# Graph attention: 28 scans of a chunk merged into three, state layout on ScalarE, eight picking turns and 32 gathers in place of seven and 36

## The edit

`PICKS` goes from 7 to 8, so 32 columns are picked and 32 gathered. Each tile that is scanned gets one more column per row (`SLOTS` = 65): in column 0 stands what is carried in from the chunk before, with a factor of 0 (`kept`, `ratio`) or an offset of -1e30 (`fence`, `r`), which ends the row before it. So one scan runs over all rows of 65 columns laid end to end: 260 elements for the own score, 260 for the maximum, 1300 for the sums, in place of 4, 4 and 20 scans of 64. ScalarE now lays out `kept` and `fence` for the next chunk (`borders_of`), writes the exponentials of `r` five times over (`ratio`), and copies the sums and the maximum into the layout of the states (`states`, after three one-hots); VectorE's copy of the maximum, its fence and two multiplications by `keep` go, one addition of the fence and two or three copies of four to twenty carried elements come. GpSimd's buffers are free at `summed`, right after the sums, and SyncE loads four turns more ahead of each store of states.

```diff
--- before.py
+++ after.py
@@ -2479,7 +2479,7 @@
 NEAR = 4
 FAR = TILES // NEAR
 PICK_COLS = 4
-PICKS = 7
+PICKS = 8
 TURNED = PICKS * PICK_COLS
 ASKED = RUN - TURNED
 ST = HD * (EX + 2)
@@ -2892,13 +2892,17 @@
             sb = lambda name, shape, dt=F32: t.sb("g_" + name, shape, dt, ctx=ctx)
             g = sb("g", [P, GB, RUN, TB])
             g0 = sb("g0", [P, TB])
-            fence = sb("fence", [P, RUN])
-            own_score = sb("own_score", [P, 2, HD, RUN])
-            e = sb("e", [P, HD, RUN])
-            a = sb("a", [P, HD, RUN])
-            m = sb("m", [P, 2, HD, RUN + 1])
-            r = sb("r", [P, HD, RUN])
-            vals = sb("vals", [P, HD, EX, RUN])
+            SLOTS, HF = RUN + 1, EX + 1
+            kept = sb("kept", [P, 2, HD, SLOTS])
+            fence = sb("fence", [P, 2, HD, SLOTS])
+            own_score = sb("own_score", [P, 2, HD, SLOTS])
+            e = sb("e", [P, HD, SLOTS])
+            a = sb("a", [P, HD, SLOTS])
+            m = sb("m", [P, 2, HD, SLOTS])
+            r = sb("r", [P, HD, SLOTS])
+            ratio = sb("ratio", [P, HD, HF, SLOTS])
+            vals = sb("vals", [P, HD, HF, SLOTS])
+            scanned = sb("scanned", [P, 2, HD, HF, SLOTS])
             st = sb("st", [P, 2, RUN, HD, EX + 2])
             near = sb("near", [P, LR, WIDE], F16)
             hot = sb("hot", [P, HB, NEAR, WIDE], BF16)
@@ -2908,9 +2912,9 @@
             mask = sb("mask", [P, TURNED, FAR])
             prod = sb("prod", [P, PICK_COLS, HD * EX, FAR])
             part = sb("part", [P, TURNED, HD * EX])
-            names = ["own", "em", "ee_ready", "st_ready", "even_kept", "odd_kept", "hot_near", "hot_far", "apart_done", "picked_out", "chosen", "table_split", "pool_first0", "pool_row0", "pool_row1", "pool_row2"]
+            names = ["own", "em", "ee_ready", "st_ready", "summed", "borders", "even_kept", "odd_kept", "hot_near", "hot_far", "apart_done", "picked_out", "chosen", "table_split", "pool_first0", "pool_row0", "pool_row1", "pool_row2"]
             names += [f"near_in{n}" for n in range(LR)]
-            with t.stage(*names) as (block, own, em, ee_ready, st_ready, even_sent, odd_sent, hot_v, hot_a, apart_done, picked, chosen, table_split, first_in, *rest):
+            with t.stage(*names) as (block, own, em, ee_ready, st_ready, summed, borders, even_sent, odd_sent, hot_v, hot_a, apart_done, picked, chosen, table_split, first_in, *rest):
                 gathered, near_in = rest[0:GB], rest[GB:]
                 state_sent = (even_sent, odd_sent)
 
@@ -2923,7 +2927,7 @@
                                 sp.wait_ge(hot_a, n - LR + 1)
                             sp.dma_start(near[:, n % LR, :], d["near"][n * WIDE:(n + 1) * WIDE].unsqueeze(0).broadcast_to([P, WIDE])).then_inc(near_in[n % LR], 16)
 
-                    ahead = lambda c: min(PICKS * (c + 1) + LR - 1, TURNS)
+                    ahead = lambda c: min(PICKS * (c + 1) + LR + 3, TURNS)
                     near_to(0, ahead(-1))
                     for c in range(CHUNKS_E):
                         near_to(ahead(c - 1), ahead(c))
@@ -2937,7 +2941,7 @@
                     p.indirect_dma_start(out=g0[:], out_offset=None, in_=d["table"], in_offset=bass.IndirectOffsetOnAxis(ap=first[:, 0:1], axis=0)).then_inc(first_in, 16)
                     for c in range(CHUNKS_E):
                         if c >= GB:
-                            p.wait_ge(st_ready, c - GB + 1)
+                            p.wait_ge(summed, c - GB + 1)
                         for j in range(ASKED):
                             at = c * RUN + j + 1
                             p.indirect_dma_start(out=g[:, c % GB, j, :], out_offset=None, in_=d["table"], in_offset=bass.IndirectOffsetOnAxis(ap=el[:, at, 0:1], axis=0)).then_inc(gathered[c % GB], 16)
@@ -2976,15 +2980,38 @@
                             last = act.activation(hot[:, n % HB, 2 + k, :], apart[:, k], ACT.Relu, scale=-1.0, bias=1.0)
                         last.then_inc(hot_a, 1)
 
+                    def borders_of(c):
+                        now = slice(c * RUN, (c + 1) * RUN)
+                        each = lambda x: x[:, now].unsqueeze(1).broadcast_to([P, HD, RUN])
+                        act.activation(kept[:, c % 2, :, 1:SLOTS], each(keep), ACT.Copy)
+                        act.activation(fence[:, c % 2, :, 1:SLOTS], each(flag), ACT.Copy, scale=NEG).then_inc(borders, 1)
+
+                    def exponents(c):
+                        act.wait_ge(em, c + 1)
+                        act.activation(ratio[:], r[:].unsqueeze(2).broadcast_to([P, HD, HF, SLOTS]), ACT.Exp).then_inc(ee_ready, 1)
+                        act.activation(vals[:, :, EX, 1:SLOTS], e[:, :, 1:SLOTS], ACT.Exp).then_inc(ee_ready, 1)
+
+                    def states(c):
+                        act.wait_ge(summed, c + 1)
+                        if c >= 2:
+                            act.wait_ge(state_sent[c % 2], 16 * (c // 2))
+                        by_head = st[:, c % 2].rearrange("p j h f -> p h f j")
+                        act.activation(by_head[:, :, 0:HF, :], scanned[:, c % 2, :, :, 1:SLOTS], ACT.Copy)
+                        act.activation(by_head[:, :, HF, :], m[:, c % 2, :, 1:SLOTS], ACT.Copy).then_inc(st_ready, 1)
+
+                    borders_of(0)
                     for n in range(LEAD):
                         hot_far(n)
                     for c in range(-1, CHUNKS_E):
                         if c >= 0:
-                            act.wait_ge(em, c + 1)
-                            act.activation(r[:], r[:], ACT.Exp).then_inc(ee_ready, 1)
-                            act.activation(e[:], e[:], ACT.Exp).then_inc(ee_ready, 1)
-                        for n in range(PICKS * (c + 1) + LEAD, min(PICKS * (c + 2) + LEAD, TURNS)):
+                            exponents(c)
+                        if c + 1 < CHUNKS_E and c >= 0:
+                            borders_of(c + 1)
+                        for i, n in enumerate(range(PICKS * (c + 1) + LEAD, min(PICKS * (c + 2) + LEAD, TURNS))):
+                            if i == 3 and c >= 0:
+                                states(c)
                             hot_far(n)
+                    states(CHUNKS_E - 1)
 
                 @block.vector
                 def _(v):
@@ -3040,6 +3067,12 @@
                     v.sem_inc(table_split, 1)
                     for n in range(LEAD):
                         hot_near(n)
+                    for k in range(2):
+                        v.memset(kept[:, k, :, 0:1], 0.0)
+                        v.memset(fence[:, k, :, 0:1], NEG)
+                    v.memset(r[:, :, 0:1], NEG)
+                    v.memset(e[:, :, 0:1], NEG)
+                    q.link(v.memset(vals[:, :, :, 0:1], 0.0))
                     mask_of(0)
                     for i in range(PICKS):
                         choose(0, i)
@@ -3047,52 +3080,42 @@
                     for c in range(CHUNKS_E):
                         k, was = c % 2, 1 - c % 2
                         now = slice(c * RUN, (c + 1) * RUN)
-                        gn, mk, sk, own_k = g[:, c % GB], m[:, k], st[:, k], own_score[:, k]
+                        gn, mk, own_k, sk = g[:, c % GB], m[:, k], own_score[:, k], scanned[:, k]
                         each = lambda x: x[:, now].unsqueeze(1).broadcast_to([P, HD, RUN])
-                        q.link(v.tensor_scalar(fence[:], flag[:, now], NEG, None, ALU.mult))
+                        along = lambda x: x.rearrange("p h j -> p (h j)")
                         if c == 0:
                             v.wait_ge(first_in, 16)
                         v.wait_ge(gathered[c % GB], 16 * ASKED * (c // GB + 1))
-                        q.link(v.tensor_tensor(a[:], gn[:, :, 20:24].rearrange("p j h -> p h j"), each(flag), ALU.mult))
-                        for h in range(HD):
-                            before = g0[:, 20 + h:21 + h] if c == 0 else own_score[:, was, h, RUN - 1:RUN]
-                            last = v.tensor_tensor_scan(own_k[:, h, :], keep[:, now], a[:, h, :], before, ALU.mult, ALU.add)
-                        q.link(last)
-                        q.link(v.tensor_tensor(e[:], own_k, gn[:, :, 16:20].rearrange("p j h -> p h j"), ALU.add))
-                        q.link(v.scalar_tensor_tensor(e[:], e[:], 0.2, e[:], ALU.mult, ALU.max))
-                        for h in range(HD):
-                            before = NEG if c == 0 else m[:, was, h, RUN:RUN + 1]
-                            last = v.tensor_tensor_scan(mk[:, h, 1:RUN + 1], fence[:], e[:, h, :], before, ALU.add, ALU.max)
-                        q.link(last)
-                        q.link(v.tensor_copy(mk[:, :, 0:1], mk[:, :, 1:2] if c == 0 else m[:, was, :, RUN:RUN + 1]))
-                        q.link(v.tensor_tensor(r[:], mk[:, :, 0:RUN], mk[:, :, 1:RUN + 1], ALU.subtract))
-                        q.link(v.tensor_tensor(r[:], r[:], each(keep), ALU.mult))
```

(40 more changed lines are left out.)

## The program it belongs to

```python
h = (x_flat @ W_gat).reshape(M, HEADS, NUM_EXPERTS)     # M = 8192, 4 heads of 4
a_src = (h * att_src).sum(-1)
a_dst = (h * att_dst).sum(-1)
e = leaky_relu(a_src[src] + a_dst[dst], negative_slope=0.2)
e_max = segment_max(e, dst, num_segments=M)
ee = exp(e - e_max[dst])
denom = segment_sum(ee, dst, num_segments=M)
alpha = ee / (denom[dst] + 1e-16)
msg = h[src] * alpha[:, :, None]
agg = segment_sum(msg, dst, num_segments=M).reshape(M, HEADS * NUM_EXPERTS) + b_gat
```

## The kernel as it stood

| what | value |
|---|---|
| time before, median of 3 runs | 10064.79 us (10056.81 to 10068.84) |
| span of the profiled execution | 10048.4 us |
| TensorE (PE) busy | 8145.5 us (81%) |
| VectorE (DVE) busy | 7005.4 us (70%) |
| GpSimd (POOL) busy | 5541.9 us (55%) |
| ScalarE (ACT) busy | 4663.9 us (46%) |
| first and last matmul of the picking (L2960) | 8057.6 and 9614.9 us |
| first and last gather of the table (L2943) | 8048.0 and 9578.7 us |
| in 8300 to 9300 us: PE, DVE, POOL, ACT busy | 845.67, 829.12, 763.04, 378.04 us |
| in 8300 to 9300 us: granted TensorE clock | 0.93 of full |

### One profiled run, no edit

One profiled execution on the slowest core, in us unless ns is written; L12 is line 12 of the kernel. 1 busy time (PEld: TensorE's weight loads), 2 busy tenths in 40 slices (PEclk: granted clock), 3 DMA queues, 4 the chain that ended last, 5 costly groups with the idle time before them and its releaser, 6 DMA issues. The chain is left out here.

```text
span 10048.4 us, 187067 instructions
## 1 busy us (share of the span) xinstructions
PE 8145.5 (81%) x76884; PEld 4885.9 (49%) x76884; DVE 7005.4 (70%) x10524; ACT 4663.9 (46%) x10721; POOL 5541.9 (55%) x5545
## 2 busy tenths in 40 slices
PE   4899899999999998477788888887767688888837
PEld 2666566656666665222222222223332577777732
DVE  7898888740000677678999999995454578888852
ACT  5333444444444434233677877784333333333322
POOL 0077777777777000174566666676243077777740
PEclk7999899989998999588899999997667589999966
DMA  5000100010001000100000000000100022222210
GB/s 182 22 24 25 58 27 25 26 38 23 23 23 37 31 24 4 35 2 1 3 2 2 2 2 2 2 2 1 1 1 1 13 44 45 51 45 45 46 51 9
DMA packets 275177, 251.33 MB, mean 25 GB/s; under 512 B 204433, under 2 KB 258449, under 8 KB 268628
## 3 DMA queue, kind: packets, MB, share of 16 engines
q1 hardware_dynamic: 97012, 219.26, 6.7%
q0 software_dynamic: 177312, 20.11, 3.4%
HBM read 178.16 MB, written 60.82 MB: 24 GB/s over the span
## 5 line engine op out<-in xcount | busy, mean ns | idle before, releaser
L2507 POOL DMA_INDIRECT sorted<-by_row_rows,r_pos x2112 | 2086.7, 988 | 2170.6 <-ACT e_xt L1354 1096.2
L2661 POOL DMA_INDIRECT sorted<-r_rows,r_pos x2112 | 2142.8, 1015 | 1153.2 <-issue 642.7
L2180 DVE TENSOR_TENSOR a_top<-bank,a_k 128x2048 f32<-128x2048 f32 x896 | 1972.5, 2278 | 8.5 <-ACT a_qs L2235 6.9
L2960 PE MATMUL bank<-g_parts,g_hot 128*128 128x256 bf16 x11088 | 1326.2, 286 | 250.0 <-issue 136.1
L2943 POOL DMA_INDIRECT g_g<-table,g_el x1188 | 1169.9, 985 | 362.3 <-issue 362.3
L2960 PEld LDWEIGHTS bank<-g_parts,g_hot 128*128 128x128 bf16 x11088 | 1133.0, 103 | 443.0 <-issue 144.1
L2382 PE MATMUL bank<-a_top,sc_pick_row 128*32 128x512 f32 x7168 | 953.2, 616 | 307.0 <-DVE a_top L2180 291.4
L2622 DVE TENSOR_TENSOR_SCAN r_work<-r_hit,r_base 128x528 f32<-128x528 bf16 (+4 forms) x1028 | 1072.8, 1044 | 33.6
L615 PE MATMUL bank<-f_space,f_proj 128*128 128x512 f32 x2048 | 988.3, 610 | 90.7 <-ACT f_space L752 82.5
L847 DVE TENSOR_TENSOR f_qa<-f_qa,bank 128x512 f32<-128x512 f32 x128 | 82.2, 684 | 1354.5 <-PE bank L624 1141.1
L2228 ACT ACTIVATE a_over<-a_k,a_qs 128x64 f32<-128x64 f32 x4096 | 1021.4, 337 | 0.0
(11 more groups left out here) (587 smaller groups left out, 11825.1 us busy)
## 6 DMA issues: line engine op xcount, KB each, us to landing
f_wm<-folded SPq DMA_DIRECT2D x16, 4608.0 KB
sorted<-r_rows,r_pos POOLq DMA_INDIRECT x2112
sorted<-by_row_rows,r_pos POOLq DMA_INDIRECT x2112, 2.1
g_near<-near SPq DMA_DIRECT2D x231, 128.0 KB
states<-g_st SPq DMA_DIRECT2D x33, 768.0 KB, 4.0
g_g<-table,g_el POOLq DMA_INDIRECT x1188
fp_raw<-t_modes SPq DMA_DIRECT2D x4, 2304.0 KB, 15.4
folded<-fp_turned SPq DMA_DIRECT2D x16, 576.0 KB, 9.3
```

What stands on the lines that cost most here:

```text
L2180: v.tensor_tensor(top[:, n % RD].rearrange("p q (h s) -> p q h s", s=S), q, kk, ALU.max).then_inc(top_done, 1)
L2507: p.indirect_dma_start(out=self.dst, out_offset=bass.IndirectOffsetOnAxis(ap=self.idx[:, k:k + 1], axis=0), in_=self.rows[:, k, :], in_off ...
L2661: p.indirect_dma_start(out=self.dst, out_offset=bass.IndirectOffsetOnAxis(ap=self.pos[:, at:at + 1], axis=0), in_=self.rows[:, part % 2, a ...
L2960: last = pe.matmul(out, hot[:, n % HB, k, j * P:(j + 1) * P], parts[:, k, s].rearrange("p f i -> p (f i)"), start=(k == 0 and s == 0), sto ...
```

## Timing with the edit

About level: a run takes 0.5% more time than it did.

The changed kernel took 10106.38 us (median of 7 runs, 10093.17 to 10127.79), the kernel before 10056.81 us beside it (7 runs, 10030.09 to 10073.25): a ratio of 1.005, 95% interval 1.0035 to 1.0065. It is slower by about 50 us. The span of the profiled execution is 10108.9 us.

A forecast was written before the change was run, and what follows sets the result against it. TensorE was taken to set the scan stage's pace, at 48.9 us a chunk against 47.7. 32 periods gave +40 us, the first chunk's extra turn +5, the end -2: about 10,110 us, range 10,050 to 10,150.

The forecast's parts named there:

- TensorE's turns and stops make the period: Scan stage, each chunk: TensorE sets the pace, 8 x 5.24 + 5.2 + 1.8 = 48.9 us, against 47.7 before.
- 1.8 us lost behind it: TensorE after an idle gap: about 1.8 us lost in the matmuls behind it, 48 matmuls taking 7.07 us against 5.24.
- The end of the stage: End of the scan stage: -2 us in the sum, beside +40 for 32 periods and +5 for the first chunk.
- the second stop goes and the first grows: TensorE's idle gaps in each chunk: the second vanishes, saving 3.0 + 1.8 us; the first goes from 4.32 to 5.2 us.
- 1 us sooner and 1.7 us longer: First gap: VectorE reaches ScalarE's exponentials about 1 us sooner, ScalarE needs about 1.7 us more before the one-hot.
- ScalarE's work ahead of the one-hot ends the stop: TensorE's first gap: ends when ScalarE, after its exponentials (estimated 1.5 us for 1300 elements) and two border copies, makes the one-hot.
- gathers held nothing up and only get cheaper: Gathers in each chunk's loop: they get cheaper with the change and held nothing up before; no size given.

## Review

### Why the prediction was right, and what it did not see

The main cause: an eighth picking turn adds 5.24 us to TensorE in each of 33 chunks, in a loop whose pace TensorE sets, and the merged scans and ScalarE's layout give back only about 4 us of it. With the eighth turn alone the kernel took 1.85% longer, at 52.7 us a chunk against 47.5; with the rest of the change beside it the period is 48.7 us, and the time 0.5% longer (ratio 1.005, 1.0035 to 1.0065). The rest of the change alone, with seven turns and 36 gathers, was no gain either: 0.44% longer, at 49.3 us a chunk, and there GpSimd's gathers set the pace (last point below).

Point by point:

- *That TensorE's turns and stops make the period.* Right. Predicted were 8 x 5.24 us, one stop of 5.2 and 1.8 us lost behind it, 48.9 us; measured 41.9 + 4.72 + 2.0 = 48.67 us. The time forecast was 10,110 us, measured 10,106 us. Part of that closeness is luck. The periods forecast for before and after, 47.7 and 48.9 us, were both 0.2 us too long, which falls out of their difference. The end of the stage was put at -2 us without a reason and came at +1.6, while the periods added 36.9 us and not 40. One-hots made a turn further ahead cut TensorE's stops from 94.5 to 40.6 us of 1000 and made the changed kernel 1.5% faster: the stop was a cause, not a shadow.
- *That the second stop goes and the first grows.* Right in both. VectorE's run from the end of the last pick to its next one-hot behind the sums shrank from 21.6 us (8713.49 to 8735.13) to 17.6 us (8704.19 to 8721.76), and the stop of 3.02 us is gone. The first grew from 4.32 to 4.72 us, less than the 5.2 forecast. The forecast's own terms, 1 us sooner and 1.7 us longer, give 5.0 and not 5.2. Measured, ScalarE began its exponentials 1.1 us sooner after the last pick (10.46 us against 11.54), and from there to TensorE's restart it took 1.5 us longer and not 1.7 (4.71 against 3.23); the exponential of 1300 elements took 1.29 us where 1.5 had been estimated. The scans had been estimated at 2.9 and 0.7 us and took 2.87 and 0.70.
- *That ScalarE's work ahead of the one-hot ends the stop.* Right. Making that exponential twice lengthened the stop from 4.72 to 5.89 us and took the kernel from 1.005 to 1.0092 of the time before. ScalarE's state copies, 4.3 us a chunk, lie beside TensorE's work in the trace and end no wait there; their cost by itself was not tried.
- *That gathers held nothing up and only get cheaper.* This step was too short. They held nothing up, but by little: 36 gathers took GpSimd 46.4 us a chunk (1188 from 8048.0 to 9578.7 us) in a period of 47.5. Fewer gathers do cost GpSimd less, and in the changed kernel no engine waits for one. But the change makes a gather dearer where it meets one of the long instructions. With seven turns and 36 gathers the merged scans took 1.0044 of the time before, at 49.3 us a chunk, because a gather that begins while VectorE runs the 2.7 us multiplication or the 2.9 us scan is held until its end (3.04 and 2.62 us in place of 0.94). With these two cut into four pieces each, everything else the same, the kernel took 0.9948 of the time before, at 46.5 us a chunk. So 32 gathers free GpSimd from a limit that the merging itself had set, and TensorE pays for that.

The Trainium skill, page "SBUF — State Buffer", section "Who interferes with whom", states that a VectorE instruction with two inputs in SBUF contends with a GpSimd instruction that reads SBUF, and that issue order decides which of the two is blocked. The trace of the seven turns with the merged scans agrees for gathers, whose offsets lie in SBUF: the multiplication and the scan both have two SBUF inputs, gathers that began inside them ended 0.73 and 0.75 us behind them, and gathers that began inside the reduction of 1024 elements (one input, 1.22 us) took 0.94 to 0.95 us. The other way round it shows no delay: the multiplication took 2.69 to 2.71 us in all 33 chunks, though a gather was at work when it began in 32 of them, and as much in the changed kernel where GpSimd stood.

### What to carry to other kernels

Before moving work from one engine to another, take what each engine needs for a chunk: here TensorE with its stops took 47.5 us, and GpSimd, whose 36 gathers never waited, 46.4. So relieving VectorE could win about 1 us a chunk while 36 gathers stood, and a turn of 5.24 us more was not repaid by the one stop that it took away (3.02 us, and about 1.8 us of slower matmuls behind it). Merging 20 short scans into one saved VectorE about 2 us a chunk, but a long instruction with two SBUF inputs held a GpSimd gather that began inside it until its end; pieces of some 0.7 us cost 0.3 us more in all here and held a gather for 0.4 us at most. And a stop of TensorE is to be read by what was handed to it ahead: one-hots for a third turn in hand were worth three times what the change cost. Whether they would be worth as much in the kernel before, or more with the long instructions cut, was not tried.

### What the runs showed of the hardware that was not expected

- A gather by indirect DMA that began inside one of VectorE's two long instructions, whose inputs both lie in SBUF, took 2.62 us in the scan and mostly 3.04 us in the multiplication, in place of 0.94 (seven turns and 36 gathers with the merged scans); inside VectorE's product that reads PSUM (0.68 us) or its reduction (1.22 us) it kept to 0.94 to 0.95 us.
- ScalarE's copy of 1280 elements into a layout with steps of 24 elements took 3.37 us, its exponential of 1300 elements side by side 1.29 us: 2.6 against 1.0 ns an element. That the steps are the reason was not tried by itself.
- 20 scans of 64 elements took about 5 us (8729.49 to 8734.5 in the kernel before), one scan of 1300 elements 2.87 us, about 2.2 ns an element.
